# Attention and gated linear layer on eight cores: a value product and a gate product moved ahead, and the weighting of the sameness table moved to GpSimd

## The chip, the cores and the metric

One Trainium2 chip, all 8 cores (two dies of four). Each core computes 64 positions of the sequence for all 4 batch rows. The metric is device microseconds of one execution, taken on the slowest core.

## What is computed

`x` and `ctx` are (4, 512, 512). The first layer adds an fp8-rounded product of the normalised `x` with `ctx`. The second is a gated linear layer in which the four batch rows play the part of the sequence (length 4, called positions 0 to 3 below), with 16 heads.

```python
x = x + (fp8(layernorm(x)) @ fp8(ctx) + mask)          # fp8: scaled by the largest absolute value of all
h = layernorm(x)                                        # then as a sequence of 4 positions
h = silu(h_prev * conv_w[:, 0] + h * conv_w[:, 1])
q, k, v, g = silu(h @ Wq), h @ Wk, h @ Wv, h @ Wg
q, k = rotate(q), rotate(k)                             # by the position's angle
score = softmax(v . router_w)                           # 2 routes a head; only the larger is kept
# position l meets position m <= l where both chose the same route;
# q is weighted with the score over the count of positions so far on that route
o = sum_m (q_l . k_m) * same(l, m) * weight(l) * v_m
x = x + (silu(g) * per_head_norm(o)) @ Wout
```

## The kernel before

The program is written by hand, engine by engine, with semaphores; nothing reorders it. Each engine runs its list in order, so a wait holds everything behind it on that engine. On every core, 128 rows make a tile: tile 0 holds positions 0 and 1 (64 rows each), tile 1 positions 2 and 3.

- **Front (to some 43 us).** All of `x` and `ctx` are loaded on SyncE's queue and VectorE searches their largest values. TensorE has nothing to do there but `keep_warm` (L749), products of an identity that nobody reads: 48 of them ahead of the product that spreads the largest value of `ctx` over the partitions (L768 to L771), then the transposes of tile 0 and 24 more (L773). When the scale `sc` is there, ScalarE writes `ctx_z` (L256) and VectorE `ctx_a` and `ctx_c` (L458, L462), four rounds each, the three fp8 pieces of `ctx`. `centre_wv` (L790) makes the centred value weights in eight units, which ScalarE takes from PSUM with `take_wv` (L260).
- **Attention of a tile** (`attend`, L775): eight products with each of the pieces z, a and c. `add_x1` (L477) scales and adds, takes mean and variance; GpSimd raises the variance to -1/2 (L720); `normalise` (L487) writes xn, and TensorE transposes it (`turn_x1`, L805).
- **Convolution and activation.** `silu_first` (L264) and `tap_here` (L272) on ScalarE, `convolve` (L492) on VectorE, `silu_y` (L281) on ScalarE give `y` of the positions.
- **Products of position l** (`project`, L814): `project_qk`, `project_v`, `project_g`, sixteen matmuls each in the trace. ScalarE takes them from PSUM: `take_qk` (L286), `take_v` (L292: the absolute route logit, v, then the tanh), `take_g` (L301).
- **Routing.** `choices(t)` (L699) on GpSimd waits for the v of both positions of a tile and makes the chosen routes, the table `same` of pairs with the same route, and the counts `cnt`. On VectorE `share_of(t)` (L533) turns the counts and the tanh into `weight`; `turn(l)` (L507) rotates q and k, `dot` (L519) makes the dot products, `pick(l)` (L541) multiplies them with `same`, and `weigh(l)` (L550) multiplies that with `weight` and then with the values, and sums into `o`.
- **End.** `square_o` (L305) on ScalarE, `head_squares` (L573) on VectorE and `head_powers` (L724) on GpSimd give the norm of the heads; `gate` (L579) and `norm` (L589) give z; `turn_z` (L849) transposes it and `project_rows` (L861) and `project_halves` (L874) multiply with Wo. `add_rows` and `add_halves` add x1, and three DMAs store.

The order of the calls on each engine is the list at its end: L317 to L356 (ScalarE), L607 to L654 (VectorE), L718 to L732 (GpSimd), L887 to L920 (TensorE). On ScalarE `square_o(0, 2)` (L342) stands ahead of `take_v(3)` (L343).

Of the kernel before, what the change touches and what calls it, by code (L numbers as in the profile page):

```python
# [10 lines left out]
def xattn_ffn_kernel(nc: bass.Bass, x, ctx, mask, w_qk, w_v_turned, w_g, w_o, w_taps, w_routes, c_ident, c_centre,  # L11
# [32 lines left out]
    with ExitStack() as es:  # L44
# [45 lines left out]
        agree, same, coef = (sb(n, [P, L, L, HEADS]) for n in ("agree", "same", "coef"))  # L90
# [32 lines left out]
        ps_v = bank[3], bank[7], bank[3], bank[7]  # L123
# [33 lines left out]
        s_route, s_cnt, s_same, s_pick, s_weight, s_x1h = (sem(f"s_{n}") for n in ("route", "cnt", "same", "pick", "weight", "x1h"))  # L157
# [47 lines left out]
        def _(act):  # L205
# [119 lines left out]
            take_own(1)  # L325
            nc.scalar.activation(silu_warm[:, :], mhalf[:, 0:1], ACT.Silu)
            silu_first()
            tap_here(0)
            silu_y(1)
            for u in range(4, 8):  # L330
                take_wv(u)
            take_qk(0)
            take_v(0)
            take_qk(1)
            tap_here(1)
# [9 lines left out]
            take_g(0)  # L345
# [13 lines left out]
        def _(dve):  # L359
# [98 lines left out]
            def ctx_a_round(l):  # L458
                nc.vector.tensor_scalar(ctx_a[:, l, :], craw[:, l, :], sc[:, 0:1], 0.5, ALU.mult, ALU.mult,  # L459
                                        saturate=False).then_inc(s_ctx_a, 1)  # L460
# [80 lines left out]
            def pick(l):  # L541

                n = l + 1
                dve.wait_ge(s_same, l // 2 + 1)
                nc.vector.scalar_tensor_tensor(out=coef[:, l, 0:n, :],
                                               in0=dots[:, DOT_AT[l] * HEADS:(DOT_AT[l] + n) * HEADS].rearrange("p (m h) -> p m h", m=n),
                                               scalar=0.5 * HDK ** -0.5, in1=same[:, l, 0:n, :], op0=ALU.mult,
                                               op1=ALU.mult).then_inc(s_pick, 1)

            def weigh(l):  # L550
                n = l + 1
                dve.wait_ge(s_weight, l // 2 + 1)
                dve.wait_ge(s_pick, l + 1)
                link(nc.vector.tensor_tensor(coef[:, l, 0:n, :], coef[:, l, 0:n, :],
                                             weight[:, l, :].unsqueeze(1).broadcast_to([P, n, HEADS]), ALU.mult))
# [59 lines left out]
            add_x1(0)  # L615
            normalise(0)
            ctx_a_round(2)
# [7 lines left out]
            normalise(1)  # L625
            convolve(1)
            turn(1)
            dot(0, 2)
            pick(0)
            pick(1)  # L630
            share_of(0)
            weigh(0)
            weigh(1)
            turn(2)
            dot(2, 1)
            head_squares(0, 2)
            dot(3, 1)
            pick(2)
            pick(3)
            share_of(1)  # L640
# [16 lines left out]
        def _(pool):  # L657
# [41 lines left out]
            def choices(t):  # L699
# [35 lines left out]
        def _(pe):  # L735
# [32 lines left out]
            keep_warm(48)  # L768
# [45 lines left out]
            def project(ps, w, l, width, blocks=range(K)):  # L814

                for k in blocks:
                    pe.wait_ge(s_y[l], (k + 1, 1, k // 2 + 1, 1)[l])
# [5 lines left out]
            def project_qk(l):  # L823
                pe.wait_ge(s_wqk, 16)
                if l:
                    pe.wait_ge(s_wve, 8)
                if l == 3:
# [3 lines left out]
            def project_v(l):  # L831
                pe.wait_ge(s_wve, 8)
                if l >= 2:
                    pe.wait_ge(s_ve, l - 1)
                project(ps_v[l], Wv[:, :, :, :].rearrange("p k h n -> p k (h n)"), l, 2 * BLOCK).then_inc(s_V, 1)
# [25 lines left out]
            def project_rows(blocks):  # L861
# [4 lines left out]
                for b in blocks:  # L866
# [4 lines left out]
                if blocks[-1] == K - 1:  # L871
                    ins.then_inc(s_E, 1)
# [110 lines left out]
```

## Time and profile before

| | us |
|---|---|
| median of 3 runs | 89.16 (88.92 to 89.61) |
| the profiled execution's own time | 89.88 |
| its span, slowest core (core 2) | 88.1 |
| spans of cores 0 to 7 | 87.5, 87.7, 88.1, 87.4, 87.4, 87.5, 87.7, 87.9 |

The span runs from a core's first instruction to its last; 1.8 us of the execution's own time lie around it. Times in the rows are microseconds from the start of that core's span. In the timeline, consecutive instructions of one line and form are one row (the second number is how long the group was busy), and what stands in square brackets is the idle time ahead of it with what ended it. The program names several tiles that share one buffer by the buffer: `craw` stands for raw, turned, v, sg and the products, `X` for o, og, z and zT, `bank` for any PSUM bank.

### The profile page before, as it was taken

The page shows a single profiled execution, that of the slowest core. Times are in us where ns is not written, and L with a number is a line of the kernel's source. Part 1 is how long each engine was busy: PE and PEld are TensorE (multiplying, and loading weights), DVE is VectorE, ACT ScalarE, POOL GpSimd, SP SyncE. Part 2 cuts the span into 40 slices and gives each one's busy share as a digit, 9 for nine tenths or more (in the row PEclk, how much of TensorE's full clock was granted, in tenths as well). Part 3 has the DMA queues.
Part 4 walks back from the last instruction along what each step waited for, and adds up shares of the span by engine and source line. Part 5 has one row for each costly group of instructions (what it writes and reads, how often), then busy time and mean ns, then how long its engine had stood idle before and what let it go on. Part 6 is the DMA issues. An engine that isn't in the chain of part 4 may idle for free.

```text
span 88.1 us, 1303 instructions; the slowest of 8 cores (87.4 to 88.1 us)
## 1 busy us (share of the span) xinstructions
PE 55.3 (63%) x439; PEld 35.9 (41%) x439; DVE 67.0 (76%) x139; ACT 45.7 (52%) x110; POOL 26.2 (30%) x40
## 2 busy tenths in 40 slices
PE   0000000392000793399999695999999999999980
PEld 0000000120000792399849461565666666442640
DVE  1073953998999999589957899963999999987330
ACT  6023569696990039069999856026626213493100
POOL 0000054859329076900001100020230796390000
PEclk9999999999999999655899999999999999999999
DMA  2999999799999999799950000022000000000221
GB/s 37 322 145 318 301 283 322 229 248 355 422 346 293 247 361 235 209 377 376 309 175 4 0 0 0 7 57 62 0 0 0 7 0 0 0 0 0 109 70 60
DMA packets 3639, 13.84 MB, mean 157 GB/s; under 512 B 817, under 2 KB 1457, under 8 KB 2481
## 3 DMA queue, kind: packets, MB, share of 16 engines
q1 hardware_dynamic: 3634, 13.77, 50.8%
q8 instruction: 3, 0.05, 0.2%
q14 instruction: 2, 0.02, 0.1%
HBM read 12.98 MB, written 0.52 MB: 153 GB/s over the span
## 4 chain that ended last, share of the span: by engine, by line
PE 45%; DVE 24%; DMA 20%; SPq 4%; ACT 2%; issue 1%; POOL 1%; ACTq 0%
PE bank L819 22%; DMA craw<-in_ctx 20%; DVE cmax L384 10%; PE bank L869 4%; PE bank L785 4%; PE bank L883 4%; DVE xmax L378 4%; PE bank L801 3%; PE bank L751 3%; SPq L169 2%; PE bank L858 2%; DVE ctx_c L464 1%; DVE ctx_a L459 1%; PE bank L810 1%; ACT y L270 1%
## 5 line engine op out<-in xcount | busy, mean ns | idle before, releaser
L235 ACT ACTIVATE squares<-X,nmean 128x512 f32<-128x512 f32 x16 | 11.1, 714 | 7.1 <-DVE nmean L396 6.9
L739 PE MATMUL bank<-mask_row,ones 1*64 1x512 f32 x8 | 3.7, 1066 | 16.7 <-DMA mask_row<-in_mask 16.7
L378 DVE TENSOR_REDUCE xmax<-squares 128x2 f32<-128x1024 f32 x8 | 9.5, 1208 | 0.3 <-ACT squares L235 0.3
L384 DVE TENSOR_REDUCE cmax<-craw 128x1 f32<-128x1024 f32 x8 | 9.4, 1213 | 0.4 <-DMA craw<-in_ctx 0.4
L257 ACT ACTIVATE ctx_z<-craw,sc 128x2048 fp8e4<-128x2048 f32 x4 | 7.9, 2001 | 3.1 <-DVEq L456 3.1
L671 POOL TENSOR_TENSOR tree<-X 128x512 f32<-128x512 f32 x4 | 5.1, 1268 | 14.0 <-DMA X<-in_x 14.0
L391 DVE BATCH_NORM_STATS2 bst<-X 128x6 f32<-128x512 f32 x6 | 3.9, 685 | 5.6 <-DMA X<-in_x 5.6
L739 PEld LDWEIGHTS bank<-mask_row,ones 1*64 1x64 f32 x8 | 0.8, 213 | 17.9 <-issue 17.9
L819 PE MATMUL bank<-Wv,y 128*64 128x264 f32 x64 | 7.7, 388 | 0.0
L819 PE MATMUL bank<-Wqk,y 128*64 128x256 f32 x64 | 7.6, 380 | 0.1
L819 PE MATMUL bank<-Wg,y 128*64 128x256 f32 x64 | 7.3, 381 | 0.0
L720 POOL TENSOR_TENSOR ln<-ln,mhalf 128x1 f32<-128x1 f32 x2 | 1.1, 548 | 20.4 <-DVE ln L485 20.4
L751 PE MATMUL bank<-ident 128*128 128x128 bf16 x72 | 6.9, 284 | 0.0
L751 PEld LDWEIGHTS bank<-ident 128*128 128x128 bf16 x72 | 6.7, 135 | 0.1
L745 PE MATMUL bank<-ident,rmax 128*128 128x128 f32 x2 | 0.8, 486 | 8.7 <-DVE rmax L428 8.7
L728 POOL TENSOR_TENSOR hrstd<-hvar,mhalf 128x16 f32<-128x16 f32 (+1 forms) x2 | 5.7, 2828 | 0.2
L819 PEld LDWEIGHTS bank<-Wqk,y 128*64 128x64 f32 x64 | 4.7, 137 | 2.3 <-issue 0.4
L819 PEld LDWEIGHTS bank<-Wv,y 128*64 128x64 f32 x64 | 4.5, 137 | 2.6 <-issue 0.2
L819 PEld LDWEIGHTS bank<-Wg,y 128*64 128x64 f32 x64 | 4.5, 137 | 2.3 <-issue 0.2
L801 PE MATMUL bank<-centre,Wvt 128*128 128x132 f32 x32 | 5.2, 331 | 0.0
L459 DVE TENSOR_SCALAR ctx_a<-craw,sc 128x2048 fp8e4<-128x2048 f32 x4 | 5.1, 1282 | 0.1
L801 PEld LDWEIGHTS bank<-centre,Wvt 128*128 128x128 f32 x32 | 5.0, 243 | 0.0
(125 smaller groups left out, 118.5 us busy)
## 6 DMA issues: line engine op xcount, KB each, us to landing
X<-in_x SPq DMA_DIRECT2D x3, 1024.0 KB, 13.0
craw<-in_ctx SPq DMA_DIRECT2D x4, 512.0 KB, 20.5
craw<-in_ctx SPq DMA_DIRECT2D x2, 1024.0 KB, 20.6
X<-in_x SPq DMA_DIRECT2D x2, 512.0 KB, 5.1
Wvt<-in_w_v_turned SPq DMA_DIRECT2D x1, 1024.0 KB, 22.0
Wqk<-in_w_qk SPq DMA_DIRECT2D x1, 1024.0 KB, 23.5
Wg<-in_w_g SPq DMA_DIRECT2D x1, 1024.0 KB, 22.6
Wo<-in_w_o SPq DMA_DIRECT2D x1, 1024.0 KB, 23.0
```

The lines of the kernel that those rows point to most:

```text
L235: ins = nc.scalar.activation(squares[:, n % 3, i % PARTS, :], X[:, i, :], ACT.Square, bias=nmean[:, i:i + 1], accum_out=None if c in MOMEN ...
L257: nc.scalar.activation(ctx_z[:, l, :], craw[:, l, :], ACT.Identity, scale=sc[:, 0:1], saturate=True).then_inc(s_ctx_z, 1)
L378: nc.vector.tensor_reduce(xmax[:, c * PARTS:(c + 1) * PARTS], squares[:, n % 3, :, :], AX, ALU.max).then_inc(s_xmax, 1)
L384: return nc.vector.tensor_reduce(cmax[:, h:h + 1], craw[:, h // 2, h % 2 * width:(h % 2 + 1) * width], AX, ALU.max, apply_absolute_value=True)
L391: ins = nc.vector.bn_stats(bst[:, i, :], X[:, c * PARTS + i, :])
L459: nc.vector.tensor_scalar(ctx_a[:, l, :], craw[:, l, :], sc[:, 0:1], 0.5, ALU.mult, ALU.mult, saturate=False).then_inc(s_ctx_a, 1)
L671: link(nc.gpsimd.tensor_tensor(here[:, :, :], X[:, at, 0:D // 2], X[:, at, D // 2:], ALU.add))
L728: nc.gpsimd.tensor_tensor(hrstd[:, those, :], hvar[:, those, :], mhalf[:, 0:n * HEADS].rearrange("p (l h) -> p l h", l=n), ALU.pow).then_i ...
L739: ins = nc.tensor.matmul(ps_mask[l // 2][rows(l % 2), :], ones[:, 0:TOK], mask_row[:, l, :], start=True, stop=True)
L751: nc.tensor.matmul(ps_spare[:, 0:P], ident16[:, :], ident16[:, :], start=True, stop=True)
L801: ins = nc.tensor.matmul(ps_wv[u % 4][:, j * BLOCK:(j + 1) * BLOCK], Wv_turned[:, 2 * h + j, k * P:(k + 1) * P], centre[:, 2 * h + j, :], ...
L819: ins = nc.tensor.matmul(ps[rows(h), 0:width], y[:, l // 2, k, rows(l % 2)], w[:, k, h * width:(h + 1) * width], start=k == 0, stop=k == K ...
```

## The change

- TensorE: `project_v(0)` goes ahead of `attend((2, 3), ...)`; it waits for the value weights piece by piece, and v of position 0 gets another bank. `project_g(0)` goes from behind `project_qk(3)` to ahead of `turn_x1(1)`. `keep_warm(48)` becomes `keep_warm(74)`. `project_rows` is no longer split around `turn_z(2)`.
- ScalarE: the second four `take_wv` go ahead (the first of them ahead of the activation table of Silu, the others ahead of `silu_y(1)`), `take_g(0)` goes ahead of `tap_here(1)`.
- VectorE: `ctx_a_round(2)` is split in halves around `normalise(0)`; `turn(1)` goes ahead of `convolve(1)`; `share_of(0)` and `turn(2)` go ahead of `pick(0)`, and `share_of(1)` ahead of `dot(3, 1)`; `weigh` no longer multiplies with the weight.
- GpSimd: `claims(t)` multiplies `same` with `weight` instead; `choices(0)` stands behind both powers instead of within their loop, at the same place in the order.

```diff
@@ banks and ScalarE
-        ps_v = bank[3], bank[7], bank[3], bank[7]
+        ps_v = bank[2], bank[7], bank[3], bank[7]
...
             take_own(1)
+            take_wv(4)
             nc.scalar.activation(silu_warm[:, :], mhalf[:, 0:1], ACT.Silu)
             silu_first()
             tap_here(0)
+            take_wv(5)
+            take_wv(6)
+            take_wv(7)
             silu_y(1)
-            for u in range(4, 8):
-                take_wv(u)
             take_qk(0)
             take_v(0)
             take_qk(1)
+            take_g(0)
             tap_here(1)
...
             take_qk(3)
-            take_g(0)
             take_g(1)
@@ VectorE
             def pick(l):
-                dve.wait_ge(s_same, l // 2 + 1)
+                dve.wait_ge(s_claim, l // 2 + 1)
...
-                                               scalar=0.5 * HDK ** -0.5, in1=same[:, l, 0:n, :], op0=ALU.mult,
+                                               scalar=0.5 * HDK ** -0.5, in1=claim[:, l, 0:n, :], op0=ALU.mult,
...
             def weigh(l):
                 n = l + 1
-                dve.wait_ge(s_weight, l // 2 + 1)
                 dve.wait_ge(s_pick, l + 1)
-                link(nc.vector.tensor_tensor(coef[:, l, 0:n, :], coef[:, l, 0:n, :],
-                                             weight[:, l, :].unsqueeze(1).broadcast_to([P, n, HEADS]), ALU.mult))
...
             add_x1(0)
+            ctx_a_round(2, 0)
             normalise(0)
-            ctx_a_round(2)
+            ctx_a_round(2, 1)
...
             normalise(1)
+            turn(1)
             convolve(1)
-            turn(1)
             dot(0, 2)
+            share_of(0)
+            turn(2)
             pick(0)
             pick(1)
-            share_of(0)
             weigh(0)
             weigh(1)
-            turn(2)
             dot(2, 1)
             head_squares(0, 2)
+            share_of(1)
             dot(3, 1)
             pick(2)
             pick(3)
-            share_of(1)
             weigh(2)
@@ GpSimd
+            def claims(t):
+
+                pool.wait_ge(s_weight, t + 1)
+                n = 2 * t + 2
+                two = slice(2 * t, 2 * t + 2)
+                nc.gpsimd.tensor_tensor(claim[:, two, 0:n, :], same[:, two, 0:n, :],
+                                        weight[:, two, :].unsqueeze(2).broadcast_to([P, 2, n, HEADS]), ALU.mult).then_inc(s_claim, 1)
+
             for t in range(OWN):
                 pool.wait_ge(s_var2, t + 1)
                 nc.gpsimd.tensor_tensor(ln2[:, t, 1:2], ln2[:, t, 0:1], mhalf[:, 0:1], ALU.pow).then_inc(s_rstd2, 1)
-                if t:
-                    choices(0)
+            choices(0)
+            claims(0)
             choices(1)
+            claims(1)
@@ TensorE
-            keep_warm(48)
+            keep_warm(74)
...
             project_qk(0)
-            attend((2, 3), "z")
-            attend((2, 3), "a")
-            attend((2, 3), "c")
             project_v(0)
+            attend((2, 3), "zac")
             project_qk(1)
+            project_g(0)
             turn_x1(1)
...
             project_qk(3)
-            project_g(0)
             project_g(1)
```

The order on VectorE, from the rotation of position 1 (three lines on `turns` and `craw`) to the first sum into o (`X<-craw`). Before:

```order
L517 TENSOR_TENSOR craw<-craw 128x256
L525 TENSOR_TENSOR craw<-craw 128x128
L525 TENSOR_TENSOR craw<-craw 128x256
L531 TENSOR_REDUCE dots<-craw 128x24
L545 SCALAR_TENSOR_TENSOR coef<-dots,same 128x8
L545 SCALAR_TENSOR_TENSOR coef<-dots,same 128x16
L536 RECIPROCAL share<-cnt 128x16
L538 SCALAR_TENSOR_TENSOR weight<-th,share 128x16
L554 TENSOR_TENSOR coef<-coef,weight 128x8
L559 TENSOR_TENSOR X<-craw,coef 128x256
L554 TENSOR_TENSOR coef<-coef,weight 128x16
L559 TENSOR_TENSOR craw<-craw,coef 128x512
```

After (line numbers are those of the changed program; the convolution of tile 1 stands ahead of the first row):

```order
L532 TENSOR_TENSOR craw<-craw 128x128
L532 TENSOR_TENSOR craw<-craw 128x256
L538 TENSOR_REDUCE dots<-craw 128x24
L543 RECIPROCAL share<-cnt 128x16
L545 SCALAR_TENSOR_TENSOR weight<-th,share 128x16
L520 TENSOR_TENSOR craw<-craw,turns 128x256
L522 TENSOR_TENSOR craw<-craw,turns 128x256
L524 TENSOR_TENSOR craw<-craw 128x256
L552 SCALAR_TENSOR_TENSOR coef<-dots,claim 128x8
L552 SCALAR_TENSOR_TENSOR coef<-dots,claim 128x16
L563 TENSOR_TENSOR X<-craw,coef 128x256
L563 TENSOR_TENSOR craw<-craw,coef 128x512
```

`share` and `weight` now stand right behind the dot products, the rotation of position 2 stands between them and the two picks (which read `claim`), and the multiplications of `coef` with `weight` are gone.

The order on TensorE, from the q and k product of position 0 (`Wqk`) to the v product of position 1 (`Wv` behind the transposes of `xn`). Before:

```order
L819 MATMUL bank<-Wqk,y 64x256 x8
L785 MATMUL bank<-ctx_z,xqT 64x512 x8
L785 MATMUL bank<-ctx_a,xqT 64x512 x8
L785 MATMUL bank<-ctx_c,xqT 64x512 x8
L819 MATMUL bank<-Wv,y 64x264 x8
L819 MATMUL bank<-Wqk,y 64x256 x8
L810 MATMUL bank<-ident,xn 128x128 x4
L819 MATMUL bank<-Wv,y 64x264 x8
```

After:

```order
L835 MATMUL bank<-Wqk,y 64x256 x8
L835 MATMUL bank<-Wv,y 64x264 x8
L799 MATMUL bank<-ctx_z,xqT 64x512 x8
L799 MATMUL bank<-ctx_a,xqT 64x512 x8
L799 MATMUL bank<-ctx_c,xqT 64x512 x8
L835 MATMUL bank<-Wqk,y 64x256 x8
L835 MATMUL bank<-Wg,y 64x256 x8
L824 MATMUL bank<-ident,xn 128x128 x4
L835 MATMUL bank<-Wv,y 64x264 x8
```

The first eight `Wv` rows have gone ahead of the three attention products, and eight of `Wg` stand ahead of the transposes of xn.

## Rows read from the trace of the kernel before

**Rows 1.** Span and mean granted TensorE clock of two cores

```profile
core 0: 87.5 us, clock 1.000
...
core 2: 88.1 us, clock 0.961
```

**Rows 2.** Timeline, TensorE of core 0: start, busy, engine, line, operation, tiles, idle before

```profile
30.08 5.33 PE L751 MATMUL bank<-ident 128*128 128x128 bf16 x48
37.02 0.49 PE L770 MATMUL bank<-ident,cmax 128*128 128x128 f32 x2 [1.62 <-DVE cmax L451]
...
42.74 1.05 PE L785 MATMUL bank<-ctx_z,xqT 128*64 128x512 fp8e4 x8 [1.59 <-ACT ctx_z L257]
```

**Rows 3.** Timeline, TensorE of core 2, the same place

```profile
36.59 0.80 PE L770 MATMUL bank<-ident,cmax 128*128 128x128 f32 x2 [2.79 <-DVE cmax L451]
```

**Rows 4.** Timeline, TensorE of core 0, second tile to the turned z

```profile
51.69 1.06 PE L785 MATMUL bank<-ctx_z,xqT 128*64 128x512 fp8e4 x8
53.55 1.05 PE L785 MATMUL bank<-ctx_a,xqT 128*64 128x512 fp8e4 x8 [0.80 <-DVE ctx_a L459]
54.81 1.05 PE L785 MATMUL bank<-ctx_c,xqT 128*64 128x512 fp8e4 x8 [0.21 <-DVE ctx_c L464]
55.70 1.95 PE L819 MATMUL bank<-Wv,y 128*64 128x264 f32 x16
57.48 1.89 PE L819 MATMUL bank<-Wqk,y 128*64 128x256 f32 x16
59.30 0.65 PE L810 MATMUL bank<-ident,xn 128*128 128x128 f32 x4
...
75.34 0.65 PE L858 MATMUL bank<-ident,X 128*128 128x128 f32 x4
```

**Rows 5.** Timeline, ScalarE of core 0

```profile
44.49 1.22 ACT L262 ACTIVATE Wv<-bank 128x264 f32<-128x264 f32 x4
...
49.50 0.91 ACT L270 ACTIVATE y<-bank,taps 128x64 f32<-128x64 f32 x4
...
66.78 0.63 ACT L307 ACTIVATE X<-X 128x512 f32<-128x512 f32 x1 [0.79 <-DVE X L571]
```

**Rows 6.** Timeline, GpSimd of core 0

```profile
62.71 0.29 POOL L703 TENSOR_SCALAR wins<-craw 128x16 f32<-128x16 f32 x1 [4.24 <-ACT craw L297]
...
64.04 0.22 POOL L717 TENSOR_TENSOR cnt<-same 128x16 f32<-128x16 f32 x1
67.84 0.27 POOL L703 TENSOR_SCALAR wins<-craw 128x16 f32<-128x16 f32 x1 [3.58 <-ACT craw L297]
...
69.49 0.22 POOL L715 TENSOR_TENSOR cnt<-pairs 128x16 f32<-128x16 f32 x1
69.85 0.57 POOL L727 TENSOR_SCALAR hvar<-hvar 128x16 f32<-128x16 f32 x1
```

**Rows 7.** Timeline, VectorE of core 0

```profile
60.50 1.13 DVE L502 SCALAR_TENSOR_TENSOR conv<-bank,taps,conv 128x128 f32<-128x128 f32 x4 [1.46 <-ACT conv L278]
61.55 0.41 DVE L513 TENSOR_TENSOR craw<-craw,turns 128x256 f32<-128x256 f32 x1
...
62.79 0.63 DVE L525 TENSOR_TENSOR craw<-craw 128x128 f32<-128x128 f32 x2
...
64.07 0.30 DVE L545 SCALAR_TENSOR_TENSOR coef<-dots,same 128x8 f32<-128x8 f32 x2
64.29 0.25 DVE L536 RECIPROCAL share<-cnt 128x16 f32<-128x16 f32 x1
...
64.79 0.17 DVE L554 TENSOR_TENSOR coef<-coef,weight 128x8 f32<-128x8 f32 x1
...
66.61 0.42 DVE L513 TENSOR_TENSOR craw<-craw,turns 128x256 f32<-128x256 f32 x1
...
69.67 0.68 DVE L525 TENSOR_TENSOR craw<-craw 128x512 f32<-128x512 f32 x1
...
73.81 0.69 DVE L582 TENSOR_TENSOR X<-X,craw 128x512 f32<-128x512 f32 x1
```

More of the change, by code:

```diff
@@ L89, in xattn_ffn_kernel @@
         pairs = sb("pairs", [P, 2, 2, HEADS])
-        agree, same, coef = (sb(n, [P, L, L, HEADS]) for n in ("agree", "same", "coef"))
+        agree, same, claim, coef = (sb(n, [P, L, L, HEADS]) for n in ("agree", "same", "claim", "coef"))
         dots = sb("dots", [P, 10 * HEADS])
@@ L156, in xattn_ffn_kernel @@
         s_y = [sem(f"s_y{l}") for l in range(L)]
-        s_route, s_cnt, s_same, s_pick, s_weight, s_x1h = (sem(f"s_{n}") for n in ("route", "cnt", "same", "pick", "weight", "x1h"))
+        s_route, s_cnt, s_same, s_pick, s_weight, s_claim, s_x1h = (
+            sem(f"s_{n}") for n in ("route", "cnt", "same", "pick", "weight", "claim", "x1h"))
         s_QK, s_V, s_G = sem("s_QK"), sem("s_V"), sem("s_G")
@@ L456, in _, with ctx_a_round @@
             dve.sem_inc(s_sc, 1)
-            def ctx_a_round(l):
-                nc.vector.tensor_scalar(ctx_a[:, l, :], craw[:, l, :], sc[:, 0:1], 0.5, ALU.mult, ALU.mult,
-                                        saturate=False).then_inc(s_ctx_a, 1)
+            def ctx_a_round(l, half_=None):
+                at = slice(0, K * D) if half_ is None else slice(half_ * K * D // 2, (half_ + 1) * K * D // 2)
+                ins = nc.vector.tensor_scalar(ctx_a[:, l, at], craw[:, l, at], sc[:, 0:1], 0.5, ALU.mult, ALU.mult,
+                                              saturate=False)
+                if half_ != 0:
+                    ins.then_inc(s_ctx_a, 1)
             def ctx_c_round(l):
@@ L812, in turn_x1, with project @@
                         ins.then_inc(s_xnT, 1)
-            def project(ps, w, l, width, blocks=range(K)):
+            def project(ps, w, l, width, blocks=range(K), pieces=None):
                 for k in blocks:
+                    if pieces:
+                        pe.wait_ge(s_wve, pieces[k])
                     pe.wait_ge(s_y[l], (k + 1, 1, k // 2 + 1, 1)[l])
@@ L826, in project_qk @@
                     pe.wait_ge(s_wve, 8)
+                if l == 2:
+                    pe.wait_ge(s_ve, 1)
                 if l == 3:
@@ L831, in project_v @@
             def project_v(l):
[L832 to L835, printed above, removed]
+                if l == 2:
+                    pe.wait_ge(s_wve, 6)
+                if l == 3:
+                    pe.wait_ge(s_ve, 2)
+                project(ps_v[l], Wv[:, :, :, :].rearrange("p k h n -> p k (h n)"), l, 2 * BLOCK,
+                        pieces=(5, 5, 6, 8) if l == 0 else None).then_inc(s_V, 1)
             def project_g(l, blocks=range(K)):
@@ L859, in turn_z, with project_rows @@
                 ins.then_inc(s_zT, 1)
-            def project_rows(blocks):
+            def project_rows():
                 pe.wait_ge(s_wo, 16)
@@ L865, in project_rows @@
                 pe.wait_ge(s_qe, 4)
-                for b in blocks:
+                for b in range(K):
                     h, j = b // 2, b % 2
@@ L870, in project_rows @@
                                                Wo[:, b, :], start=b == 0, stop=b == K - 1)
-                if blocks[-1] == K - 1:
-                    ins.then_inc(s_E, 1)
+                ins.then_inc(s_E, 1)
             def project_halves(l):
@@ L914, in _ @@
             project_g(3, (3,))
-            project_rows((0, 1, 2))
+            project_rows()
             turn_z(2)
-            project_rows((3,))
             turn_z(3)
```

## Prediction

> **What bounds the kernel now.** I read the spans of all cores first. The slowest, core 2, has 88.1 us at a mean granted clock of 0.961, core 0 has 87.5 us at 1.000 [rows 1]; cores 3, 4 and 5 have 87.4 to 87.5. The profile page is of core 2, but the sum below is made on core 0, where no clock disturbs it, and the clock is a term of its own.
>
> Then I read TensorE's timeline. On core 0 the first 48 idle products take 5.33 us, TensorE idles 1.62 us, and the spreading of ctx's maximum takes 0.49; the first attention product starts at 42.74 after 1.59 us of waiting for ScalarE's ctx_z [rows 2]. On core 2 the gap ahead of the spreading is 2.79 us and the same product takes 0.80 [rows 3]: the clock has fallen from its upper level (2.4 GHz) to its lower one (1.2) in the gap. That is what lies between the 87.5 and the 88.1.
>
> From 51.69 on TensorE has two waits on VectorE, 0.80 and 0.21 us, ahead of the pieces a and c of the second tile, and then nothing but products until it turns z at 75.34 [rows 4]. By that alone it is the bound, and the change fills its two waits. But VectorE's timeline says that it is as tight: after a 1.46 us wait ahead of the second convolution at 60.50, its rotation starts at 61.55 and it goes on without a wait of note to `gate(0, 2)` at 73.81 [rows 7], whose z is what TensorE turns at 75.34. Two engines arrive together. So a gain on one is worth nothing unless the other comes earlier too, and a new wait on VectorE counts in full.
>
> **The front: 26 more idle products.** Their aim is the gap. On core 2 they can give back what the clock costs, 0.6 us by the spans; on core 0 nothing, since TensorE waits for ctx_z anyway [rows 2]. Price: core 0's 48 took 5.33 us, 0.111 each, so 26 more would take 2.9 us in a gap of 1.62, 1.3 us too many, if all ran at that pace. But the product right behind the gap took 0.49 and not 0.80, so the clock rose in or before the gap; at double pace all 26 take 1.45 and fit. I take 0 for the price (bounds 0 and +1.3) and -0.6 for the gain (bounds -0.6 and 0).
>
> **ScalarE ahead of the activations.** One `take_wv` costs 0.27 us net (four in 1.22, the last with its tail) and now stands ahead of the table load; y of position 0 started at 49.50 right behind that chain [rows 5]. So the first q and k product comes 0.27 later. The other three go into ScalarE's wait for the convolution. On core 2 a wait would cover the 0.27, so its bounds are 0 and +0.27; I take +0.27.
>
> **v of position 0 ahead of the second tile.** v takes 57.48 - 55.70 = 1.78 us. It starts at 51.69 + 0.27 = 51.96 and ends at 53.74; a and c have been written by then or shortly after (c's product waited until 54.81). The three pieces follow without waits, at 0.89 us each (55.70 - 54.81): 53.74 + 2.65 = 56.4, against 55.70 before [rows 4]. So TensorE has saved 1.0 us of waits, yet the second tile's attention ends **0.6 to 0.7 us later**, since v used to stand behind it. I take 0.6, as the first pieces overlap a little. The half of `ctx_a_round(2)` ahead of `normalise(0)` fills VectorE's wait for GpSimd's power and speeds up c, which is no longer awaited: 0.
>
> **g of position 0 ahead of the transposes.** xn comes 0.6 later. The q and k product of position 1 takes 1.82 (59.30 - 57.48) and g 1.7: the transposes start at 56.3 + 1.8 + 1.7 = 59.9 and not at 59.30 [rows 4], so g costs nothing and all behind it is 0.6 late: taps, convolution, y, v of position 1.
>
> **Rotation 1 ahead of the convolution.** It takes 62.79 - 61.55 = 1.24 us and fits into the 1.46 us wait [rows 7]. VectorE is through with the convolution at 61.55 + 0.6 = 62.15, with the dot products 1.28 us later (64.07 - 62.79), at 63.43.
>
> **share_of(0) ahead of rotation 2: the new wait.** It needs GpSimd's counts. They ended at 64.26 (start 64.04, 0.22 long), after a chain from 62.71 that ScalarE's copy of v of position 1 releases [rows 6]. Before, `share_of(0)` followed at 64.29 with the picks ahead of it, just in time [rows 7]. The v of position 1 is not earlier now but 0.6 later, so the counts come at 64.86. VectorE waits from 63.43 to 64.88, **1.4 us**, and behind the waiting instruction stand the rotation of position 2 (ready long since), the picks and both sums. Rotation 1's gain is lost there.
>
> From then on: `share_of(0)` starts 0.6 late; ahead of the sums now also stand rotation 2 (+1.24) and the picks (+0.22, from 64.07 to 64.29), and two multiplications of coef are gone (-0.20 each, 0.17 and the gap behind it [rows 7]). o of position 1 is ready 0.6 + 1.24 + 0.22 - 0.40 = **1.66 us** later, at 66.61 + 1.66 = 68.27.
>
> **The second wait.** On ScalarE the square of o at 66.78 waited for exactly that sum [rows 5], and `take_v(3)` stands behind it. So v of position 3, long computed, is taken 1.66 late, `choices(1)` starts at 67.84 + 1.66 = 69.50, and the counts end at 69.71 + 1.66 = 71.37 [rows 6]. VectorE, from 68.27, has the dots of position 2 and the squares to do, 1.82 us (69.67 less the end of rotation 2 at 67.85), to 70.09. Then the moved `share_of(1)` waits to 71.39, **1.3 us**. From 69.67 to the gate at 73.81 were 4.14 us with `share_of(1)` in them; less 0.20 for one coef multiplication that is 3.94: gate at 75.33, **+1.5** [rows 7]. TensorE has g out of the way and waits over 2 us for z; its remaining products (some 10 us) follow in their old length. The removed multiplication of `weigh(3)` gives at most 0.2, the unsplit `project_rows` costs about as much where z of position 2 waits behind it: 0.
>
> **GpSimd.** `claims` has no row. The nearest are the count of 0.22 us and, at the other end, the 0.57 us of an operation of 128x16 at 69.85 [rows 6], which runs beside VectorE's two-operand product from 69.67 to 70.35 and ends right behind it, at 70.42 [rows 7]. I take 0.3. `claims(0)` lies beside rotation 2 (1.24), `claims(1)` beside `dot(3, 1)` (1.44): 0 for either price, +0.3 for z if `claims(1)` pushes GpSimd's long power behind it past the gate.
>
> The Trainium skill (SBUF — State Buffer, Who interferes with whom) says that VectorE instructions with two SBUF inputs and GpSimd instructions that read SBUF exclude one another for the whole instruction, the first to start going first. The 0.57 us agree. By that rule `claims(0)` could be held to the end of the rotation's three products; this is rival C.
>
> **Sum.** Core at full clock: 87.5 + 1.5 + 0.1 (half of the bounds left on the late side) = 89.1 us, against the slowest core's 88.1: +1.0 on the profiled execution, 89.88 to 90.9. The median of the runs is 0.7 below that execution, perhaps since fewer of their cores lose the clock; where they lose none, there is nothing to give back, and the change costs +1.6. Between +1.0 and +1.6 I take +1.25: **90.4 us**.
>
> **Rivals.**
> A. *The counts are in time, and TensorE decides* (faster). Place: VectorE's two waits for the counts. If they don't arise, the end is TensorE's, which has saved 1.0 us of waits and lost 0.27: 87.5 - 0.7 = 86.8, 1.3 below the 88.1 of the slowest core, so 89.16 - 1.3 = 87.9 us. It decides only if the counts come before 63.43, 1.4 us earlier than the v of position 1 allows. 0.05.
> B. *The delays are smaller and the clock's gain larger* (within 1%). The 0.27 is covered and the attention ends only 0.3 late: +1.2 on a full-clock core, -0.6 for the clock: 89.8. For it: core 2's clock loss hides a gain of more than 0.6, as its own maximum came 0.4 us before core 0's. 0.20.
> C. *GpSimd is held off by VectorE.* `claims(0)` ends 0.2 after rotation 2 and `claims(1)` delays the power by 0.3: 90.8. Against it: VectorE stands still during both `choices`, which then run unhindered. 0.15.
> D. *The clock still falls, or the idle products run over.* +0.6 more than forecast: 91.0. Against it: core 0's gap of 1.62 us cost no clock, and 26 more products leave a gap below that on core 2 too. 0.10.
>
> **How the numbers follow.** Forecast 0.50, A 0.05, B 0.20, C 0.15, D 0.10. About 1%, 0.9 us, is what a measurement tells from no change. Slower by over 1% is beyond 90.05: forecast, C and D, 0.75; within 1%: B, 0.20; faster: A, 0.05. The range leaves out A and the outer parts of B and D: 89.6 to 91.1.
>
> **What would show it.** Right: on VectorE a wait of 1.4 us ahead of `share<-cnt` with GpSimd's count as releaser, and a second of 1.3; o of position 1 1.7 us later; TensorE waiting over 2 us for z; no wait ahead of a and c; no core with the long gap ahead of the spreading. Wrong: if `share<-cnt` starts without a wait, or if z comes no later while TensorE still arrives last.

## The result, and the profile after

| | before | changed |
|---|---|---|
| median (us) | 89.31 (88.92 to 89.61, 4 runs) | 92.06 (91.55 to 92.50, 4 runs) |
| the profiled execution | 89.88 | 92.19 |
| its slowest core | core 2, 88.1 | core 0, 90.2 |

The ratio is **1.031, 95% interval 1.024 to 1.038**: slower, as forecast, but by 2.75 us where 1.25 were forecast (over the 89.16 of the three executions known then), and outside the range of 89.6 to 91.1.

The view of all cores of the changed kernel shows two kinds of core:

```profile
core 0: 90.2 us, clock 0.981
...
core 3: 88.0 us, clock 1.000
```

Cores at 1.000 have 88.0 to 88.4 us, against 87.4 and 87.5 of before; cores at 0.981 have 89.2 to 90.2. In the four runs together 11 core spans at 1.000 lie between 87.7 and 88.6 and 21 at a lower clock between 88.9 and 90.4; the slowest core of every run is one of the latter. The page of core 0 shows where its clock is lost. Its clock row has one digit for each of 40 equal slices of the span, the granted clock in tenths, where 9 is 90% or more; two slices of 2.25 us near 80 us are below that:

```profile
PEclk9999999999999999999999999999999999569999
```

TensorE's timeline on core 0 (start, busy, line, operation, tiles, idle before):

```profile
30.21 5.44 PE L765 MATMUL bank<-ident 128*128 128x128 bf16 x74
37.16 0.49 PE L784 MATMUL bank<-ident,cmax 128*128 128x128 f32 x2 [1.51 <-DVE cmax L454]
...
52.11 1.98 PE L835 MATMUL bank<-Wv,y 128*64 128x264 f32 x16
...
55.62 1.06 PE L799 MATMUL bank<-ctx_c,xqT 128*64 128x512 fp8e4 x8
56.48 1.93 PE L835 MATMUL bank<-Wqk,y 128*64 128x256 f32 x16
...
76.73 0.94 PE L878 MATMUL bank<-ident,X 128*128 128x128 f32 x4 [2.33 <-DVE X L596]
77.60 1.12 PE L835 MATMUL bank<-Wg,y 128*64 128x256 f32 x4
78.51 4.53 PE L889 MATMUL bank<-Wo,X 128*64 128x512 f32 x16
...
83.89 3.67 PE L902 MATMUL bank<-Wo,X 128*64 128x256 f32 x32 [0.26 <-ACT X L316]
```

The same stretch on core 3, where the clock stays:

```profile
75.98 0.66 PE L878 MATMUL bank<-ident,X 128*128 128x128 f32 x4 [2.28 <-DVE X L596]
76.57 0.65 PE L835 MATMUL bank<-Wg,y 128*64 128x256 f32 x4
77.21 3.65 PE L889 MATMUL bank<-Wo,X 128*64 128x512 f32 x16
...
81.71 3.67 PE L902 MATMUL bank<-Wo,X 128*64 128x256 f32 x32
```

The reader is to see three things. The 74 idle products of core 0 take 5.44 us where 48 took 5.33, and the gap behind them is almost as long as before [rows 2]; on the other seven cores they take 5.53 to 6.98 us and leave at most 1.42. They delay nothing: on every core of both kernels the spreading product starts 6.94 to 6.95 us behind the first of them. The second tile's attention stands without waits, and z is turned at 76.73 where it was 75.34 [rows 4], after a wait of 2.33 us that was not there. And behind that wait four products of g take 1.12 us on core 0 and 0.65 on core 3: TensorE is at its lower level (1.2 GHz) there; below, a core is said to fall where its granted clock goes to that level. From the turned z to the halves of Wo it takes 7.16 us (83.89 - 76.73) on core 0 and 5.73 on core 3: the fall costs **1.4 us**.

VectorE of core 0 from the dot products on, then GpSimd and ScalarE of core 0:

```profile
62.99 0.55 DVE L538 TENSOR_REDUCE dots<-craw 128x24 f32<-128x384 f32 x1
64.97 0.25 DVE L543 RECIPROCAL share<-cnt 128x16 f32<-128x16 f32 x1 [1.43 <-POOL cnt L722]
...
71.30 0.25 DVE L543 RECIPROCAL share<-cnt 128x16 f32<-128x16 f32 x1 [1.19 <-POOL cnt L720]
...
75.13 0.68 DVE L586 TENSOR_TENSOR X<-X,craw 128x512 f32<-128x512 f32 x1
75.99 0.69 DVE L596 TENSOR_TENSOR X<-X,hrstd 128x512 f32<-128x512 f32 x1 [0.17 <-POOL hrstd L742]
```

```profile
47.67 0.99 POOL L733 TENSOR_TENSOR ln<-ln,mhalf 128x1 f32<-128x1 f32 x1 [9.55 <-DVE ln L492]
...
65.51 0.37 POOL L728 TENSOR_TENSOR claim<-same,weight 128x32 f32<-128x32 f32 x1 [0.64 <-DVE weight L545]
...
69.50 0.27 POOL L708 TENSOR_SCALAR wins<-craw 128x16 f32<-128x16 f32 x1 [3.62 <-ACT craw L298]
...
71.84 0.70 POOL L728 TENSOR_TENSOR claim<-same,weight 128x64 f32<-128x64 f32 x1 [0.58 <-DVE weight L545]
```

```profile
68.44 0.63 ACT L308 ACTIVATE X<-X 128x512 f32<-128x512 f32 x1 [1.68 <-DVE X L575]
...
69.03 0.38 ACT L298 ACTIVATE craw<-bank 128x264 f32<-128x264 f32 x1
```

Both waits stand where they were forecast, 1.43 and 1.19 us long (forecast 1.4 and 1.3), with GpSimd's counts as releaser. The second comes about as forecast: ScalarE's square of o waits for VectorE's sum until 68.44, v of position 3 is taken behind it at 69.03, and `choices(1)` starts at 69.50. The gate at 75.13 is 1.3 us later than at 73.81 [rows 7]; forecast was 75.33. The two cores' spreading products start 0.14 us apart (37.16 against 37.02), so this delay is 1.2.

So core 0's span grew by 0.14 (front) + 1.25 (z behind the spreading: 76.73 - 75.34 - 0.14) + 1.31 (all behind z: 13.47 against 12.16) = 2.7 us, 87.5 to 90.2. On core 3 what lies behind z takes 12.0 us, 0.14 less than on core 0 before.

### The profile page after: what moved, and what is told of

The parts are those of the page before. It is cut to its first block, busy times and chain, and to the rows that moved or that the text cites. A ratio compares the mean times of both kernels' runs of the same rounds, so it can differ in the third digit from the quotient of the medians.

```text
span 90.2 us, 1353 instructions; the slowest of 8 cores (88.0 to 90.2 us)
## 1 busy us (share of the span) xinstructions
PE 54.6 (61%) x465; PEld 36.1 (40%) x465; DVE 66.4 (74%) x136; ACT 45.5 (50%) x110; POOL 26.9 (30%) x42
## 4 chain that ended last, share of the span: by engine, by line
PE 27%; DVE 26%; DMA 19%; ACT 9%; POOL 8%; SPq 4%; issue 3%; DVEq 0%; ACTq 0%
DMA craw<-in_ctx 19%; DVE cmax L387 10%; PE bank L835 9%; PE bank L799 6%; PE bank L889 5%; ACT ctx_z L258 4%; PE bank L902 4%; DVE xmax L381 4%; POOL hrstd L742 3%; SPq L170 3%; PE bank L878 1%; DVE conv L509 1%; POOL ln L733 1%; POOL agree L712 1%; DVE x L487 1%
## 5 line engine op out<-in xcount | busy, mean ns | idle before, releaser
L835 PE MATMUL bank<-Wg,y 128*64 128x256 f32 x64 | 8.0, 397 | 0.0
L464 DVE TENSOR_SCALAR ctx_a<-craw,sc 128x2048 fp8e4<-128x2048 f32 (+1 forms) x5 | 5.3, 1068 | 0.1
L471 DVE TENSOR_SCALAR ctx_c<-ctx_a 128x2048 fp8e4<-128x2048 fp8e4 x4 | 4.9, 1227 | 0.1
L759 PEld LDWEIGHTS bank<-ident,rmax 128*128 128x128 f32 x2 | 0.5, 310 | 10.8 <-issue 10.8
```

Of the source, the lines that this page charges most:

```text
L464: ins = nc.vector.tensor_scalar(ctx_a[:, l, at], craw[:, l, at], sc[:, 0:1], 0.5, ALU.mult, ALU.mult, saturate=False)
L471: nc.vector.tensor_scalar(ctx_c[:, l, :], ctx_a[:, l, :], HW_MAX / 2, -HW_MAX / 2, ALU.min, ALU.max, saturate=False).then_inc(s_ctx_c, 1)
L835: ins = nc.tensor.matmul(ps[rows(h), 0:width], y[:, l // 2, k, rows(l % 2)], w[:, k, h * width:(h + 1) * width], start=k == 0, stop=k == K ...
```

## The experiments

The theory after the result (T1): the order of `share_of`, the rotation and `claims` delays z by 1.2 us, this opens a wait ahead of z, and the clock, which falls in that wait or right behind it, makes the products behind z 1.1 to 1.4 us longer. Rivals: the longer products have another cause (T2), and the delay comes from elsewhere, as from the split `ctx_a_round(2)` or the claims (T3). The runs fell on four chips, called B to E here; chip A is that of the comparison above (it may be one of them). A ratio is to the kernel before on the same chip. On chip C the times are medians of all executions, without a ratio; there the kernel before came out at 91.56, 91.72 and 91.88, so smaller differences than 0.3 us say nothing.

**Chip B: one edit of the changed kernel each** (before: 91.72 us, most of its cores at a mean clock of 0.93 to 0.99; it has no trace on this chip, so where it loses that clock is not known).

```diff
 e1   project_g(3, (0, 1, 2))
+     keep_up(30)              # 30 bf16 idle products into a bank nobody reads
      turn_z(0)
 e2 -  share_of(0)
       turn(2)
+      share_of(0)
 e3 -  square_o(0, 2)          # ScalarE
       take_v(3)
+      square_o(0, 2)
 e4 -  ctx_a_round(2, 0)
       normalise(0)
-      ctx_a_round(2, 1)
+      ctx_a_round(2)
```

e1: 

> The changed kernel with 30 products of the identity (into a bank that is free by then) ahead of the turning of z, in TensorE's wait of 2.3 us. Theory 1 (the clock falls in that wait, and the products behind it, 9.4 us long on core 3 and 10.8 on core 0, are what my sum lacked): z comes at the same time, no core has a clock under 1.00 behind it, the slowest core gives back 1.3 to 1.6 us, ratio to the kernel before about 1.015. Theory 2 (the waits on VectorE and ScalarE alone cost the 3%): ratio stays at 1.03, the products change nothing.

e2: 

> The changed kernel with the rotation of position 2 ahead of share_of(0) again. If the wait of 1.4 us for the counts is what delays the sums, the rotation (1.25 us) goes into it: share starts at the same time, the picks then wait for the claims on GpSimd (0.37 us and the way there and back), so o of position 1 comes 0.7 us earlier, and z as well; TensorE's wait falls from 2.3 to 1.6 us. Ratio to before 1.015 to 1.022, more of it given back if the clock then holds on some cores. If the counts were not the cause, nothing moves.

e3: 

> The changed kernel with the square of o on ScalarE behind the taking of v of position 3. If the second wait (1.2 us ahead of share_of(1)) comes from the square, which holds the taking of v back, v is taken 1.0 us earlier, the second wait shrinks to 0.2 us, and z comes 1.0 earlier: TensorE's wait 1.3 us, ratio 1.01 to 1.02. If GpSimd itself is the limit, the wait stays.

e4: 

> The changed kernel with the third round of ctx_a in one piece behind normalise(0) again. In the changed kernel GpSimd's power beside the half took 0.99 us instead of 0.55 and normalise(0) came 0.45 late. If VectorE's half holds GpSimd off, the power takes 0.55 again and xn comes 0.45 earlier. But ScalarE's chain (one unit of weights more ahead of the table load) is late by 0.28 of this anyway, so y of position 0 comes earlier by 0.0 to 0.1 and the time does not move (ratio 1.03). If the half is what makes the front late, the second tile's attention ends 0.3 earlier and the ratio is 1.025.

| | us | ratio | wait ahead of z, core 0 | cores' clock |
|---|---|---|---|---|
| e4 | 92.15 | 1.011 (1.003 to 1.019) | 2.3 | 0.981 on 3 and 4 |
| e1 | 91.01 | 0.994 (0.990 to 0.998) | 0.50 | 0.99 to 1.000 |
| e2 | 93.41 | 1.025 (1.014 to 1.037) | 2.72 | 0.97 to 0.98 on six |
| e3 | 90.07 | 0.987 (0.981 to 0.993) | 1.48 | 0.99 to 1.000 |

In e4 the whole `ctx_a_round(2)` gives GpSimd its short power back and xn comes earlier, but TensorE then waits for ScalarE's y instead. GpSimd and TensorE of e4's core 3:

```profile
47.31 0.55 POOL L732 TENSOR_TENSOR ln<-ln,mhalf 128x1 f32<-128x1 f32 x1 [9.57 <-DVE ln L492]
```

```profile
48.50 0.66 PE L823 MATMUL bank<-ident,xn 128*128 128x128 f32 x4 [0.68 <-DVE xn L496]
...
50.01 1.95 PE L834 MATMUL bank<-Wqk,y 128*64 128x256 f32 x16 [0.57 <-ACT y L271]
```

Counted from the spreading product, z is turned after 39.57 us in e4's core 0 (76.35 - 36.78) as in the changed kernel's (76.73 - 37.16). The split is thus not the cause, and e4 serves as the changed kernel on this chip. Its cores 0 to 5 all wait 2.29 to 2.32 us for z; of these cores 3 and 4 fall and span 89.9, and the other four span 88.3 to 88.7. Cores 6 and 7 wait only 1.46 us: their granted clock is 0.81 from 68.6 to 73 us, so that TensorE arrives later. e1 leaves the order alone and puts products in the wait. TensorE of e1's core 0:

```profile
74.26 1.85 PE L873 MATMUL bank<-ident 128*128 128x128 bf16 x30
76.61 0.66 PE L884 MATMUL bank<-ident,X 128*128 128x128 f32 x4 [0.50 <-DVE X L596]
...
77.84 3.65 PE L895 MATMUL bank<-Wo,X 128*64 128x512 f32 x16
```

No core falls, every one has the 3.65 us, and the time is 1.1 us below e4. In none of the ten executions of e1 is a core's mean clock below 0.987, where one fall behind z gives 0.981. That is T1 against T2. e1's slowest core, core 4, shows a third value of the clock, as all four cores of its die do in e1, e2 and e3, 0.81 for some 5 us from 69 to 72 us on:

```profile
PEclk9999999999999999999999999999999889999999
```

e3 takes `take_v(3)` out from behind the square, which is the second wait's cause in the prediction. VectorE of e3's core 0:

```profile
70.16 0.25 DVE L543 RECIPROCAL share<-cnt 128x16 f32<-128x16 f32 x1 [0.35 <-POOL cnt L720]
...
73.99 0.68 DVE L586 TENSOR_TENSOR X<-X,craw 128x512 f32<-128x512 f32 x1
```

The wait is 0.35 instead of 1.19, TensorE waits for z for 1.5 us on cores 0 to 3 and for 0.63 to 0.83 us on cores 4 to 7, no core falls in the trace, and the time is 2.1 us below e4: some 0.8 by the shorter wait, the rest the clock that no core loses. Moving one call on ScalarE behind another gives that back. One of e3's ten executions (91.70 us) has a core at 0.974 and 89.7 us; without a trace of it, a fall behind such a shorter wait is not excluded.

e2 was to let rotation 2 run in the first wait. It missed. VectorE of e2's core 0:

```profile
62.17 0.55 DVE L538 TENSOR_REDUCE dots<-craw 128x24 f32<-128x384 f32 x1
64.18 0.43 DVE L520 TENSOR_TENSOR craw<-craw,turns 128x256 f32<-128x256 f32 x1 [1.46 <-ACT craw L291]
...
65.44 0.25 DVE L543 RECIPROCAL share<-cnt 128x16 f32<-128x16 f32 x1
...
66.26 0.25 DVE L552 SCALAR_TENSOR_TENSOR coef<-dots,claim 128x8 f32<-128x8 f32 x2 [0.37 <-POOL claim L728]
```

The rotation waits 1.46 us itself, for ScalarE's q and k of position 2. These and the counts are ready at nearly the same time; the rotation only covered GpSimd's claim, and without it the picks wait 0.37. From the dots the picks start after 4.09 us, in the changed kernel after 3.66.

**Chip C: both kernels again, and the parts of the weighting** (before: 91.72 and 91.88 in the two groups).

```diff
 e7 (before)   -keep_warm(48)
               +keep_warm(74)
 e8, e11       the edit of e3, and
 -  project_g(3, (0, 1, 2))
 +  project_g(3)
    turn_z(0)
    turn_z(1)
 -  project_g(3, (3,))
 e10           the edit of e1
 e12           pick, weigh, share_of and turn(2) behind dot(0, 2) as before; no claims
```

e5 and e9 are the changed kernel unedited, e6 the kernel before.

e5: 

> The changed kernel as it is, on the chip of the other experiments, with its own profile. The kernel before ran at 91.7 us there and not at 89.3. Theory 1 (the change trades a fall of the clock in the front for one in the wait for z): where the kernel before is slower by itself, the changed one is not slower in the same measure, ratio 1.00 to 1.015, time 92 to 92.5 us as in the experiment with ctx_a in one piece. Theory 2 (a fixed 1.3 to 2.7 us more): ratio 1.03, 94.5 us.

e6: 

> The kernel before as it is, with a profile on this chip. Theory 1: the 2.4 us over the first profiled execution are clock: the granted clock is down on most cores in the front (0.5 from some 35 to 43 us), the first attention product starts up to 2 us later than ScalarE's ctx_z would allow; perhaps there is a second fall elsewhere. Rival: something outside TensorE (loads, the store) is slower on this chip, and the products start and end as in the first profile. Ratio 1.00.

e7: 

> The kernel before with 74 idle products instead of 48 and nothing else of the change. If the front's fall of the clock is what makes the kernel before slow on this chip, it goes: all cores at 0.98 to 1.00, spans of 87.5, 89.5 us, ratio 0.975. If the idle products only cost, the ratio is 1.00 to 1.01.

e8: 

> The changed kernel with the square of o behind the taking of v of position 3 (as in the third experiment) and the last quarter of g of position 3 ahead of the turning of z, where TensorE waits. The wait for z was 1.47 us in the third experiment; the quarter takes 0.6 of it, so the wait is 0.9 to 1.0 us and the products behind z are 0.6 shorter: 0.6 us below that experiment, ratio 0.98. If the wait for z costs clock only above some length, no core falls. If z itself decided nothing, the time would stay at the third experiment's.

e9: 

> The changed kernel as it is, beside the next three. Where TensorE's clock holds its upper level into the wait for z, some cores fall to half in it and end 1.3 to 1.5 us behind the others, and the ratio is 1.02 to 1.03; where the clock is already reduced ahead of that wait (0.81 on one die in the profiles of the second set), none falls to half, and the ratio is near 1.00.

e10: 

> The first experiment's kernel again, now beside the changed one. If the fall in the wait for z is the missing term, it ends 1.0 to 1.6 us before the changed kernel wherever that one falls to half, and at the same time where it doesn't. If not, both are equal within 0.5 us everywhere.

e11: 

> The square of o behind v of position 3 and the last quarter of g ahead of the turning of z, again, beside the changed kernel: z 1.0 us earlier and the products behind it 0.6 shorter, 1.6 us below a core of the changed kernel that keeps its clock (86.4 to 86.6 against 88.0), 1% or more below the kernel before.

e12: 

> The changed kernel with the weighting back on VectorE: pick, weigh and the order behind the first dot products as before (picks, share, sums, rotation 2; share_of(1) behind dot(3, 1)), all else of the change kept. The counts still come at the same time, but the sums of positions 0 and 1 then run right behind share_of(0), ahead of the rotation: o of position 1 is ready 0.9 us earlier than in the changed kernel, v of position 3 too, the second wait goes. The three coef products cost 0.6 us. Gate and z come 0.7 to 0.9 earlier, TensorE's wait is 1.5 us, fewer cores fall: ratio 1.00 to 1.01. If moving the weighting to GpSimd was a gain, this one is slower than the changed kernel by 0.4 us or more.

| | us | cores 0 to 3 | cores 4 to 7 |
|---|---|---|---|
| e6, before | 91.56 | 88.8 to 89.5 | 87.4 to 88.2 |
| e7 | 91.31 | 89.1 to 89.3 | 87.4 to 88.4 |
| e5, changed | 91.14 | 88.3 to 89.1 | 87.8 to 88.5 |
| e9, changed | 91.14 | 88.4 to 89.0 | 87.9 to 88.3 |
| e8 | 91.13 | 88.3 to 88.6 | 86.9 to 87.4 |
| e11 | 90.93 | 88.2 to 88.5 | 87.0 to 87.5 |
| e12 | 90.55 | 88.3 to 88.7 | 87.0 to 87.5 |
| e10 | 91.98 | 89.1 to 89.7 | 87.9 to 88.5 |

Here the changed kernel is not slower at all, 0.6 us below the runs of before beside it. The clock rows of the pages of e6 and e5 say why:

```profile
PEclk9999999999999999569999999999988888889999
```

```profile
PEclk9999999999999999999999999999988888889999
```

On cores 0 to 3 the granted clock is 0.81 from some 65 to 80 us in both traces (on cores 4 to 7 for 5 to 6.5 us, beginning between 64 and 68). This takes away TensorE's slack: e5's core 0 waits 0.61 us for z and not 2.33, so a later z costs less and no clock falls to the lower level. What remains is the fall in front that e6 has (the 5 and 6 in its row) and e5 has not; e7, which takes it from the kernel before, is at 91.31, so by the medians the front is about half of the 0.6. The Trainium skill (TensorE: Matmul & The Clock Gate, Part 1: The HAM clock gate) tells of a limiter that takes a whole die to 13/16, 1.95 GHz; the level of 0.81 agrees, and on this chip every core of a die has it. On chip B it does not agree with e4, where cores 6 and 7 have the 0.81 and cores 4 and 5 of their die stay at 1.00. e10 was to repeat e1 and came out the other way: where the wait is short, 30 idle products of 2.14 us run past z and cost 0.8 against e9. One of its six executions is at 93.56, with cores 4 and 5 at 0.94, which no trace explains.

Cores 4 to 7 are nearer to the first comparison. There e12 takes 0.9 off e9: TensorE of core 5 turns z at 74.98 against 75.85, the spreading products being at 36.25 and 36.32. VectorE of e12's core 5:

```profile
65.96 0.43 DVE L578 TENSOR_TENSOR X<-craw 128x256 f32<-128x256 f32 x1
...
70.79 0.25 DVE L543 RECIPROCAL share<-cnt 128x16 f32<-128x16 f32 x1
...
73.46 0.68 DVE L589 TENSOR_TENSOR X<-X,craw 128x512 f32<-128x512 f32 x1
74.23 0.69 DVE L599 TENSOR_TENSOR X<-X,hrstd 128x512 f32<-128x512 f32 x1
```

o of position 1 comes ahead of rotation 2 again, `share<-cnt` of tile 1 waits for nothing, and the norm does not wait for the power (0.17 in the changed kernel, behind a claim of 0.70 us). So some 0.8 of the delay comes from the moved weighting. e8 and e11, which keep the claims but take `take_v(3)` ahead of the square and all of g of position 3 ahead of z, are as fast on these cores.

**Chip D: the wait put into the kernel before.**

```diff
 e13, e14 (VectorE)
+for i in range(4):             # four reductions nobody reads, 2.4 us
+    nc.vector.tensor_reduce(xmax[:, i:i + 1], x1[:, 0, :], AX, ALU.max)
 gate(0, 2)
 e14 (TensorE)
+keep_up(40)
 turn_z(0)
```

e15 is the changed kernel, e16 joins e12 and the g edit of e8.

e13: 

> The kernel before with four idle reductions of 0.65 us on VectorE ahead of gate(0, 2): z comes 2.4 to 2.6 us later, and TensorE, which arrived with z, waits as long as in the changed kernel. If a wait costs only its length, a core at full clock ends 2.5 us later (87.5 to 90.0) and the products behind z keep their 9.5 us to the last one. If the clock falls in the wait, some cores need 1.3 to 1.6 us more for them, and their clock shows it: slowest core 91.5, ratio 1.04.

e14: 

> The same with 40 products of the identity (2.2 us) on TensorE in that wait. z comes as late as there. If the fall of the clock is what the thirteenth run shows, no core falls here and the slowest is at 90.0 to 90.3 us, 1.3 us below it. If the delay is all, both are equal.

e15: 

> The changed kernel again, for the state of this chip. Upper level up to the wait for z: cores at 0.98 with spans 1.3 us or more above those at 1.00, ratio 1.02 to 1.03. One die at 0.81 from some 66 us on: none falls to half, ratio 0.99 to 1.00.

e16: 

> The twelfth kernel (weighting back on VectorE) with the last quarter of g of position 3 ahead of the turning of z. TensorE's wait of 1.5 us takes the quarter (0.6), so the products behind z are 0.6 shorter: 0.4 to 0.6 us below the twelfth, 1.4 us below the changed kernel where its clock holds, ratio 0.975 to 0.985.

Before: 90.01. e13: 93.39, ratio 1.038 (1.034 to 1.043). e14: 92.34, ratio 1.026 (1.021 to 1.031). e15: 94.34, ratio 1.048 (1.044 to 1.053). e16: 94.62, ratio 1.051 (1.047 to 1.056).

TensorE of e13's core 0, and of e14's:

```profile
77.81 0.66 PE L860 MATMUL bank<-ident,X 128*128 128x128 f32 x4 [2.35 <-DVE X L592]
78.39 1.08 PE L821 MATMUL bank<-Wg,y 128*64 128x256 f32 x4
79.26 4.06 PE L871 MATMUL bank<-Wo,X 128*64 128x512 f32 x12
```

```profile
75.36 2.41 PE L855 MATMUL bank<-ident 128*128 128x128 bf16 x40
77.78 0.66 PE L866 MATMUL bank<-ident,X 128*128 128x128 f32 x4
78.37 0.65 PE L821 MATMUL bank<-Wg,y 128*64 128x256 f32 x4
79.02 2.79 PE L877 MATMUL bank<-Wo,X 128*64 128x512 f32 x12
```

z is turned at the same time in both, and only the unfilled one has the long products, on six of its eight cores, where the filled one has them on none. A wait of 2.35 us in a kernel that has nothing of the change costs 2.3 us by the delay and another 1.05 us by the clock (93.39 - 92.34). That shows the clock's part of T1; the delay's part rests on e3 and e12. In e13 the two cores that keep the clock behind z wait as long as the six. On four of the six the turning of z and g still run at full speed (0.66 and 0.65 us) and only the Wo products are long: core 2 falls 1.4 us behind the end of its wait.

e15 missed by far: it is the changed kernel's worst time, with no fall to the lower level in it. Its clock row and TensorE of its core 0:

```profile
PEclk9999999999999999999999998888888888888888
```

```profile
56.39 2.32 PE L835 MATMUL bank<-Wqk,y 128*64 128x256 f32 x16
...
78.07 0.75 PE L878 MATMUL bank<-ident,X 128*128 128x128 f32 x4
```

All eight cores have 0.81 from some 54 us until TensorE is done, the q and k product takes 2.32 us and not 1.93, and TensorE does not wait for z: it is the bound. e16, which helps VectorE alone, therefore gains nothing. The kernel before, e13 and e14 ran on the same chip without that level.

**Chip E: the number of idle products**, meant to tell whether these or the filled waits bring the 0.81.

```diff
 e17 (changed)  -keep_warm(74)
                +keep_warm(48)
 e18            the edit of e7
```

e17: 

> The changed kernel with the 48 idle products of before instead of 74; all else as in the changed kernel. Theory L1 (the 26 extra idle products bring the granted clock of 0.81 that the changed kernel showed from 54 us on to its end): where the kernel before keeps its clock on this chip, this one keeps it too behind the front, ratio 1.025 to 1.038. Theory L2 (the filled waits behind 51 us bring it: v, g and the second tile's attention without gaps): the 0.81 stays, ratio 1.04 to 1.05. If the chip shows no stretch of 0.81 in either kernel, the run tells nothing of the two, and only whether the front's clock falls to 0.5 again with 48 products (+0.5 us on some cores).

e18: 

> The kernel before with 74 idle products instead of 48; nothing else. Theory L1 (the idle products bring the 0.81): where the chip gives the changed kernel 0.81 from 54 us on, this one gets it as well, ratio 1.01 to 1.025. Theory L2 (the filled waits bring it): no 0.81, the front keeps its clock, ratio 0.993 to 1.000. On a chip without such stretches: 0.993 to 1.000 by either, from the front alone.

Before: 89.13. e17: 92.21, ratio 1.033 (1.024 to 1.041). e18: 89.10, ratio 0.998 (0.994 to 1.001). Neither kernel shows a stretch of 0.81, so that question stays open. What they give: with 74 idle products all cores of e18 are at 0.997 to 1.000, and with 48 five cores of e17 fall in front (0, 1, 3, 6 and 7). TensorE of e17's core 6, at both places:

```profile
36.50 0.80 PE L784 MATMUL bank<-ident,cmax 128*128 128x128 f32 x2 [2.73 <-DVE cmax L454]
...
77.06 1.12 PE L878 MATMUL bank<-ident,X 128*128 128x128 f32 x4 [2.29 <-DVE X L596]
```

The idle products in front keep the clock and are worth 0.2% by the ratio, which its interval does not tell from nothing; the loss of 3% is there without the 26 more.

## Why the prediction was wrong

- **The clock behind z: the step that failed.** "TensorE has g out of the way and waits over 2 us for z; its remaining products (some 10 us) follow in their old length." The wait is 2.28 to 2.33 us. The products follow in their old length on three cores of eight; on five the clock falls at or just behind the turning of z and they take 1.3 to 1.4 us longer, and the slowest core is one of these. The sum had nothing for this. I had priced the same thing in front, from [rows 3], and did not ask whether a wait that I forecast myself, nearly as long, would do it again. e1, e13 and e14 show that the unfilled wait is the cause.
- **The delay of VectorE: right in place and order, 0.3 to 0.5 too large.** Forecast +1.6 for a core at full clock; core 3 has 51.6 us from its spreading product to its end where it had 50.5, so +1.1; the spans of the full-clock cores are 88.0 to 88.4 after 87.4 and 87.5. The gate came 0.2 earlier than the forecast's 75.33, as `choices(1)` took 1.80 us from its start to `share<-cnt` (forecast 1.89), and 3.83 from there to the gate (forecast 3.94). e3 shows the second wait's chain through ScalarE as forecast, e12 that the weighting is most of the delay, 0.8 us.
- **"the rotation of position 2 (ready long since)": wrong, though no term hung on it.** e2 shows that it is ready only with the counts, so it could not have filled the first wait either.
- **The front.** The second tile's attention (56.48 against 55.70), the free g and the hidden idle products came as forecast. The clock's gain of 0.6 was too large: no core falls in front any more, but e18 puts the change by it at -0.2 us, interval -0.5 to +0.1. The trace of before shows why. Its core 1 falls there too (mean clock 0.981), yet its first attention product comes 5.72 us behind its spreading product (42.91 - 37.19), as on core 0 (42.74 - 37.02) [rows 2]; core 0 waits 1.59 us for ctx_z there, and on core 1 the slower products have taken that wait up:

```profile
37.19 0.49 PE L770 MATMUL bank<-ident,cmax 128*128 128x128 f32 x2 [2.19 <-DVE cmax L451]
...
42.91 1.05 PE L785 MATMUL bank<-ctx_z,xqT 128*64 128x512 fp8e4 x8
```

Core 6 has 5.73, core 7 6.03, and only core 2, which stays at the lower level longest, 6.74. A fall in front thus costs between nothing and 1.0 us; behind z there is no such wait to take it up.

- **`claims`.** Forecast 0.3 each and hidden; they take 0.37 and 0.70, and the second pushes the power so that the norm waits 0.17. Rival C had the place, not the size: `claims(0)` ends at 65.88, 0.11 us behind the first of the rotation's three products and not behind the third, and `claims(1)` at 72.54, 0.17 behind VectorE's product that ends at 72.37. It was not the 1.4 us.
- **The sum.** +1.1 for the delay and +1.4 for the clock on the slowest core, less what the front gives, is near the 2.3 of the profiled executions. Rival D had the clock falling, but in front and for 0.6.
- **What stays open.** The loss of 4.8% on chip D comes with the 0.81 from 54 us on. Which part of the change brings it there, and why not on the other chips, was not settled. Nor does any run show why, with equal waits, some cores fall and others not. Of the delay of 1.2 us, some 0.4 is left in e12; the second tile's attention, which ends 0.6 late, would account for it, but no run takes back v of position 0 or `take_wv(4)` alone. No version here is shown to beat the kernel before where that one keeps its clock: e3 has 0.987 on chip B, where before runs at mean clocks down to 0.93, and it was not run on another chip by itself.

## What to carry to other kernels

A wait of TensorE that a change opens has two prices: its length as far as the end moves, and the clock behind it. Wherever a forecast has TensorE waiting some 2 us or more, price the products behind the wait at the lower level as well; here that doubled the loss. And move a consumer ahead only if its producer's chain, here through a square on ScalarE, moves ahead too.

## What the hardware showed that was not expected

- Of cores with the same wait of 2.28 to 2.35 us some fall to the lower level and some do not (5 of 8, 2 of 6, 6 of 8 and 7 of 8 in the changed kernel, e4, e13 and e17). In e2 cores 2 and 3 kept the clock with waits of 2.72 and 2.73 us and core 6 lost it with 1.99. With waits of 1.39 to 1.56 us ahead of z, in the traces of e3, e4, e5 and e9, none fell.
- The length of the wait alone does not decide. In front of the kernel before, core 4 had a gap of 2.95 us and kept the clock; e13's core 4 had one of 1.65 us and lost it.
- The fall can come after the wait: e2's core 6 ends its wait at 77.14 us, has 1.00 from 77.0 to 78.6 and 0.50 from 78.8 to 81.0.
- The granted clock has a third value, 0.81: on chip C for 15 us on cores 0 to 3, beginning at 65 or 68, and for 4 to 6.5 us on cores 4 to 7, on chip B for some 5 us on one die or, in e4, on two cores of it, on chip D in the changed kernel on all cores from 54 us on. Sixteen products of 1.93 us take 2.32 there. The same pair of kernels compared at -0.6 us on chip C, +2.75 on A and +4.3 on D, with no edit between them.
- GpSimd's power on one column took 0.99 us beside VectorE's half of `ctx_a_round(2)` and 0.55 with the whole behind it (e4); z came no earlier by it.
